# Recurrent stage of a four-layer graph stack: step inputs and states of the 462- and 420-column steps start 32 bytes further in their buffers

**Trace summary.** One profiled execution on the slowest core, in us unless ns is written; L12 is line 12 of the kernel. 1 busy time (PEld: TensorE's weight loads), 2 busy tenths in 40 slices (PEclk: granted clock), 3 DMA queues, 4 the chain that ended last, 5 costly groups with the idle time before them and its releaser, 6 DMA issues. The chain is left out here.

```text
span 2291.3 us, 44373 instructions
## 1 busy us (share of the span) xinstructions
PE 2142.7 (94%) x17363; PEld 1881.6 (82%) x17363; DVE 1368.9 (60%) x2712; ACT 1153.7 (50%) x2183; POOL 496.2 (22%) x1165
## 2 busy tenths in 40 slices
PE   6999999999969989999999999999999897979998
PEld 5888888888859978888888889988887786858886
DVE  5787877777856644443334434444443677957776
ACT  1454355445523457644444534444433565648886
POOL 4455544544530000000000000000000221014554
PEclk9999999999989999999999999999999898989999
DMA  3011011011121110000000000000000331012221
GB/s 109 25 57 45 22 46 57 20 43 52 38 93 55 55 49 19 1 19 1 1 1 19 19 1 1 1 1 1 1 1 0 120 114 60 1 31 63 77 73 51
DMA packets 76518, 82.47 MB, mean 36 GB/s; under 512 B 6624, under 2 KB 74080, under 8 KB 75488
## 3 DMA queue, kind: packets, MB, share of 16 engines
q1 hardware_dynamic: 76384, 80.53, 11.2%
HBM read 55.34 MB, written 25.17 MB: 35 GB/s over the span
## 5 line engine op out<-in xcount | busy, mean ns | idle before, releaser
L334 PE MATMUL ps<-R 128*128 128x256 f32 (+3 forms) x8136 | 1492.5, 344 | 36.4 <-DVE R L1571 12.9
L334 PEld LDWEIGHTS ps<-R 128*128 128x128 f32 x8136 | 1311.4, 191 | 200.3 <-DVE R L1571 13.1
L1252 ACT ACTIVATE late_half<-ps,lstm_bias 128x512 f32<-128x512 f32 (+2 forms) x460 | 283.5, 669 | 382.7 <-PE ps L334 382.6
L376 POOL TENSOR_TENSOR ln_veps<-ln_mv,eps_tile 128x2 f32<-128x2 f32 x128 | 28.5, 223 | 1322.5 <-DVE ln_mv L359 1322.5
L886 PE MATMUL ps<-H 128*128 128x256 f32 x1024 | 241.0, 385 | 12.2 <-issue 9.0
L886 PEld LDWEIGHTS ps<-H 128*128 128x128 f32 x1024 | 190.1, 192 | 36.9 <-issue 9.8
L304 POOL TENSOR_TENSOR H<-H 128x128 f32<-128x128 f32 x384 | 180.7, 504 | 92.1 <-DVE H L402 91.0
L1287 DVE TENSOR_TENSOR late_half<-late_half 128x1024 f32<-128x1024 f32 (+2 forms) x32 | 37.6, 1176 | 186.9 <-ACT late_half L1252 186.9
L1249 ACT ACTIVATE late_half<-late_half 128x1024 f32<-128x1024 f32 (+2 forms) x66 | 68.1, 1032 | 124.4 <-DVE late_half L1292 78.4
L1289 DVE TENSOR_TENSOR late_half<-late_half 128x1024 f32<-128x1024 f32 (+2 forms) x32 | 37.6, 1175 | 132.6 <-ACT late_half L1252 132.6
L355 DVE BATCH_NORM_STATS2 ln_stats<-H 128x6 f32<-128x256 f32 x256 | 95.9, 417 | 5.8 <-POOL H L304 2.5
(11 more groups left out here) (204 smaller groups left out, 2577.4 us busy)
## 6 DMA issues: line engine op xcount, KB each, us to landing
H<-in_x SPq DMA_DIRECT2D x64, 256.0 KB, 4.0
residual<-H SPq DMA_DIRECT2D x32, 256.0 KB, 2.2
H<-residual SPq DMA_DIRECT2D x32, 256.0 KB, 4.0
arena<-residual SPq DMA_DIRECT2D x32, 256.0 KB, 2.8
residual<-arena SPq DMA_DIRECT2D x32, 256.0 KB, 2.2
H_state<-residual SPq DMA_DIRECT2D x32, 256.0 KB, 2.7
out<-H_state SPq DMA_DIRECT2D x32, 256.0 KB, 2.2
arena<-in_wih SPq DMA_DIRECT2D x4, 1024.0 KB, 4.9
```

Source lines behind the costliest of these rows:

```text
L334: mm = pe.matmul(out, lhsT(a), rhs(b), start=start and n == 0, stop=stop and n == len(PASSES) - 1)
L1252: ins = act.activation(into[q][:, m, 0:x.cols], gate_ps(q, m, x.cols), ACT.Tanh if q == TANH_G else ACT.Sigmoid, bias=lstm_bias[:, x.p - 1 ...
```

**Starting point.**

| what | value |
|---|---|
| median of 3 executions | 2289.23 us (2285.69 to 2296.71) |
| profiled execution: its time, its span | 2293.09 us, 2291.3 us |
| TensorE (PE) busy | 2142.7 us, 94% |
| TensorE weight loads (PEld) busy | 1881.6 us, 82% |
| VectorE (DVE) busy | 1368.9 us, 60% |
| ScalarE (ACT) busy | 1153.7 us, 50% |
| mean granted TensorE clock | 0.978 |

**Computes.**

```python
def _lstm_last(Wih, Whh, bih, bhh, xs):
    bias = bih + bhh
    def step(carry, x_t):
        h, c = carry
        g = x_t @ Wih.T + h @ Whh.T + bias
        i, f, gg, o = jnp.split(g, 4, axis=-1)
        c = jax.nn.sigmoid(f) * c + jax.nn.sigmoid(i) * jnp.tanh(gg)
        h = jax.nn.sigmoid(o) * jnp.tanh(c)
        return ((h, c), None)
...
for p in range(1, MAX_SKIP + 1):
    nw = Tv // p
    wins = h[:, :nw * p, :].reshape(Bv * nw, p, Hd)
    last = _lstm_last(Wih[p - 1], Whh[p - 1], bih[p - 1], bhh[p - 1], wins)
    idx = jnp.arange(nw) * p + (p - 1)
    h = h.at[:, idx, :].set(last.reshape(Bv, nw, Hd))
```

**Change tried.** A step gets an offset `indent`: 8 words (32 bytes), but no more than the columns that its buffer has to spare. That is 8 for the 462- and 420-column steps of p = 3 and 0 for all 512-column steps. Its columns in `xin` and `hin` are written and read from that offset on: two writes of the input (one by ScalarE, one by VectorE), two writes of the state (VectorE), and TensorE's reads of both. Gate buffers, cell and PSUM stand where they stood. Instructions, their order, sizes and waits are the same.

```diff
+    INDENT = 8
     CHUNKS = {1: [8] * 16, 2: [16] * 8, 3: [22] * 4 + [20] * 2, 4: [32] * 4}
...
             self.cols = self.graphs * self.nw
             self.gates = gates_of(j)
+            self.indent = min(INDENT, COLS - self.cols)
...
+        def operand(self, v):
+
+            return v[:, :, self.indent:self.indent + self.cols]
+
+        def operand_window(self, v):
+
+            return self.operand(v).rearrange("p k (b w) -> p k b w", b=self.graphs)
...
-                act.activation(x.as_window(xin[x.s][:, 0]), x.window(), ACT.Copy).then_inc(x_hi[x.s], 1)
+                act.activation(x.operand_window(xin[x.s][:, 0]), x.window(), ACT.Copy).then_inc(x_hi[x.s], 1)
...
-                dve.tensor_tensor(x.as_window(xin[x.s][:, 1]), x.window(), x.as_window(raw(xin[x.s][:, 0])),
+                dve.tensor_tensor(x.operand_window(xin[x.s][:, 1]), x.window(), x.operand_window(raw(xin[x.s][:, 0])),
                                   ALU.subtract).then_inc(x_ready[x.s], 1)
...
-                    c.step(dve.tensor_scalar(x.part(hin[s][:, 0]), bi, 1.0, None, ALU.mult))
+                    c.step(dve.tensor_scalar(x.operand(hin[s][:, 0]), bi, 1.0, None, ALU.mult))
                     c.settle()
-                    dve.tensor_tensor(x.part(hin[s][:, 1]), bi, x.part(raw(hin[s][:, 0])), ALU.subtract)\
+                    dve.tensor_tensor(x.operand(hin[s][:, 1]), bi, x.operand(raw(hin[s][:, 0])), ALU.subtract)\
                        .then_inc(hid_ready[s], 1)
...
-                                          lambda h: src[s][:, h, k, 0:x.cols], a == 0, a == len(operands) - 1)
+                                          lambda h: x.operand(src[s][:, h])[:, k, :], a == 0, a == len(operands) - 1)
```

**Estimate beforehand.** TensorE was taken to bound the p = 3 steps, the only ones changed. Of 1,368 x 5 ns = 6.8 us, a tenth or two, about 1 us, was expected to go, for 2288 us, range 2280 to 2296 us.

**After the run.** New time over old: 0.9974, so close to no change.

The changed kernel takes 2285.70 us (median of 12 executions, 2282.82 to 2288.84) where the kernel before, run beside it, takes 2290.95 us (median of 12, 2285.69 to 2299.24). The ratio of the two is put at 0.9974, with a 95% interval of 0.9965 to 0.9984: about 6 us, 0.26%, faster. The plain difference of the two medians is 5.25 us.

What follows compares the result with a forecast made beforehand.

Steps and rivals of the forecast that it cites:

- the likeliest case: Whole kernel: no change of the p = 3 matmuls; chance of staying within 0.5% put at 0.87.
- TensorE sets the pace in these steps: p = 3 steps: TensorE's 1,368 matmuls are busy for 281.8 us, with 1.0 us of idle time before them.
- VectorE's and ScalarE's writes to the new place don't count: p = 3 steps: VectorE waits 5 to 7 us for each step's gates, so a few nanoseconds on writes change nothing.
- The surplus of some 5 ns as the price of the removal: p = 3 matmuls: shorter reads cost some 5 ns more beside their columns than full ones; removal gives 6.8 us, 0.3%.
- I take a tenth or two of it: p = 3 matmuls: mean gain taken as a tenth or two of the 6.8 us, about 1 us.
- The strongest rival, all of the 18 to 19 ns hanging on the start: p = 3 matmuls: gives back 25.7 us, for 2263 us; no own chance, faster by over 0.5% has 0.07.

**Why the prediction was right on the size of the time and wrong on the likeliest case.**

**The main cause.** The change makes the 1,368 matmuls of the p = 3 steps follow each other sooner, by moving the place from which TensorE reads their moving operand by 32 bytes. A 462-column matmul takes 206.7 ns from start to start where it took 211.7 ns, a 420-column one 190.0 ns where it took 193.3 ns. 912 x 5.0 ns + 456 x 3.3 ns = 6.1 us; the busy time of these matmuls fell by 281.8 - 275.7 = 6.1 us, the stretch between two fixed instructions around the p = 3 steps by 5.85 us, and the median, by the ratio of 0.9974, by 6.0 us.

**TensorE sets the pace in these steps: right.** In a timeline of VectorE the spacing of the steps fell by just what 96 matmuls lost: from 20.32 to 19.84 us for 462 columns and from 18.56 to 18.24 us for 420, while 512-column steps, which the change leaves alone, kept 21.76 us.

**VectorE's and ScalarE's writes to the new place don't count: right.** VectorE still waits for gates in each p = 3 step of the changed kernel, 4.0 to 7.2 us. With the input alone or the state alone moved, which other instructions write, a 462-column matmul took the same 208.3 ns. And with the weights moved by 32 bytes in place of both, so that every write of input and state went to offset 0 of its buffer (which stood 128 bytes further as a whole), the 462-column matmuls reached 206.7 ns as well.

**The surplus of some 5 ns as the price of the removal: right in size, with some luck.** The prediction took the 19.2 and 18.3 ns that the short reads cost over a column per cycle, set them against the 13.4 ns of the full reads, and priced the removal of the difference at 1,368 x 5 ns = 6.8 us. Measured are 6.1 us. The surplus is now 14.2 ns (462 columns) and 15.0 ns (420). The luck is in the 13.4 ns: the full reads happened to stand well. With their moving operand 32 bytes further they took 233.3 ns, a surplus of 20.0 ns. Nor is some 13 ns a floor for every length: a column per cycle is 106.7 ns for 256 columns, and in layer 2, a later stage, the median distance of two starts of 256-column matmuls fell from 120 to 114 ns when the weights alone moved by 64 bytes.

**The step that failed: "I take a tenth or two of it", about 1 us.** Nine tenths of it went (6.1 of 6.8 us). The prediction found no link of the surplus to the start and took the length, which stays, as an equal or better explanation. The runs show that it was the place in the main: in a bad place the surplus was 19.2 ns with 462 columns, 18.3 with 420 and 20.0 with 512, in the best place that was measured 14.2, 13.9 and 13.4 ns. The length decides which places are bad. With 462 columns the distance was 211.7 ns from 0 and 64 bytes and 206.7 ns from 16 and 32; with 420 columns 193.3 ns from 0 and 128 bytes, 190.0 from 32 and 188.9 from 64. The forecast of no change as the likeliest case was therefore wrong; that 2285.7 us lie in the range of 2280 to 2296 us and within 0.5% of before is owed to the small price of the whole surplus difference, not to that step. The forecast moved the time by about 1 us and the change moved it by about 6.

**The strongest rival, all of the 18 to 19 ns hanging on the start: wrong.** The best place found, 64 bytes for 420 columns, still leaves 188.9 - 175.0 = 13.9 ns.

**What makes a place good.** The places of both reads count. With the weights at their old place, 462-column matmuls took 211.7 ns with the moving read from 0 and 64 bytes and 206.7 ns from 16 and 32. Layer 2 has 384 matmuls of 512 columns whose moving operand stayed in place when the weights were moved, and they went from 226.7 to 233.3 ns with the weights 32 bytes further and with 64 bytes alike. In the recurrent stage the same two runs also moved the buffer of the moving operands, by 128 and 256 bytes, so there the two reads are not separated: with the weights moved by 64 bytes a moving read from 0 took 206.7 ns and one from 32 bytes 211.4 ns, the reverse of what they take with the weights at 0. The weight loads run beside the matmuls (82% of the span for them and 94% for the matmuls in the kernel before), and the runs are evidence that the two reads influence each other.

How is open. A difference of the two addresses that counts within 128 bytes is excluded: 462 columns took 211.7 ns with the moving operand 64 bytes further and 206.7 ns with the weights 64 bytes further (and the moving buffer 256, which changes nothing in such a count). One that counts over 256 bytes or more is not excluded. What went before counts too: with the weights 64 bytes further, 462-column matmuls from the same places ran at 210.0 ns in the first steps of two chunks and, after a wait of TensorE of 1.11 us, at 206.7 ns in the later ones. Nor does the surplus come from the width of the load: with 64 weight columns in place of 128 a load took 135 ns in place of 188, and the matmuls took 210.7, 206.7, 191.7 and 230.0 ns (462 from 0, 462 from 32 bytes, 420, 512), so the surplus stayed.

The Trainium skill, on the page "SBUF — State Buffer", section "Who interferes with whom", gives TensorE two SBUF read ports, one for the moving operand and one for the weight load, independent of each other, and says of the engines among themselves that "PE and ACT never wait on anyone." The moved weights are at odds with full independence of the two reads: with the weights of layer 2 alone 32 bytes further a 512-column matmul took 6.6 ns longer, while its moving operand stood where it had stood. A wait of the one read for the other was not seen by itself, but the measured distances decide over the table. The Trainium skill's page "TensorE: Matmul & The Clock Gate", section "Back-to-back issue gap", puts the gap of an isolated matmul of N columns at N / 2.4 + 2.5 ns when the clock is at full speed; by it an estimate is 215.8 ns for 512 columns, 195.0 for 462 and 177.5 for 420. The matmuls here are not isolated but a stream with a weight load each, and the trace of the changed kernel has 226.7, 206.7 and 190.0 ns, 11 to 12.5 ns above.

**The full reads had nothing to gain from the same shift.** With the moving operands of the 512-column steps 32 bytes further too, a step of 96 matmuls took 22.40 us for 21.76 us, and that kernel took 2311.3 us. This shift of the moving operand gains only in the p = 3 steps, 281.8 of the kernel's 2291.3 us.

**What to carry to other kernels.**

When TensorE is back to back and the distance of two matmuls is known to a few tenths of a nanosecond, compare its surplus over a column per cycle between lengths: a length with a larger surplus (here 5 ns) may have that much to give by moving its operands a few words, and matmuls x surplus difference is a fair price for it (6.8 us here, where 6.1 came). It is no bound: the length that is compared with may itself stand badly. The good place must be measured for each length and again after the weights move: the same 32 bytes gave 5.0 ns to 462 columns and cost 512 columns 6.6 ns. The distance in one trace decides this far better than the time of a kernel, which here spread by 0.6%.

**What the runs showed of the hardware that was not expected.**

- The distance of back-to-back matmuls hangs on where the operands start: 462 columns 206.7 or 211.7 ns, 420 columns 188.9 to 193.3 ns, 512 columns 226.7 or 233.3 ns, with a granted clock of 1.00 (the full 2.4 GHz) in the stretches compared.
- The place of the weights counts by itself: in layer 2, with the moving operand unmoved, 512-column matmuls went from 226.7 to 233.3 ns with the weights 32 or 64 bytes further, and the median distance of 256-column ones from 120 to 114 ns with 64 bytes.
- For 420 columns the place of the moving read counts over at least 128 bytes: 193.3 ns from 0, 188.9 from 64 and 193.3 from 128.
- Narrower weight loads can make the matmuls slower: 230.0 ns with loads of 64 columns, 226.7 ns with 128, for the same 512-column reads.
